# Two layers of a perceiver on one core: the second cross attention with its low query part over all 128 rows, factors one head later, and a reordered prologue

## The chip, the cores and the metric

One core of a Trainium2 chip runs the whole program in one launch. The metric is the device time of one execution in microseconds. TensorE (PE) multiplies, VectorE (DVE), ScalarE (ACT) and GpSimd (POOL) work on what it leaves, and SyncE (SP) issues all the transfers from its own queue, in order.

## The reference

The input is x, 128 queries of 256 features, and a context of 12544 rows of 256 features. The result of each step is added to x:

```python
x = x + L0_xattn(layernorm(x), ctx, ctx, mask)      # 16 heads of 16: softmax(q k^T / 4, masked) v, all 12544 keys
x = x + L0_attn(layernorm(x))                       # local window and latents, 128 tokens
x = x + L0_ffn(layernorm(x))                        # 8 experts, 2 chosen
x = x + L1_xattn(layernorm(x), ctx)                 # 16 heads of 64: keys and values from layernorm(x) and from ctx @ Wm
x = x + L1_attn(layernorm(x))                       # linear attention, 128 tokens
x = x + L1_ffn(layernorm(x))                        # 16 experts, 2 chosen
```

In the second cross attention the context's part of the keys and the values is one and the same product, ctx @ Wm (256 by 1024), with no mask.

## The kernel before, in words

**Blocks.** Both cross attentions walk over the 12544 context rows in 14 blocks of 896 (7 tiles of 128; a running softmax joins the blocks). Where a product needs more than float16, an operand is held as a high and a low half in float16, and three of the four products of halves are made. The context is loaded in float32, turned on TensorE (`context`, L1478), split by ScalarE (`leading`, L802) and VectorE (`trailing`, L993), kept in `ctxT` and stored to DRAM, from where the second attention loads it again.

**Periods.** A block is 16 periods, one for each head, and every engine runs through the same list, `Cross.period`. In a period TensorE makes the scores of head h (`scores`, L1530, and in the second attention L1538 too), VectorE takes them in with the running minimum of the negated scores (`maximum`, L1020), ScalarE makes the exponential (`exps`, L829) one period later. Between them TensorE projects one tile of values ahead of time (`project_keys`, L1490: six products of 512 columns in the second attention), turns probabilities (`turn`, L1441, heads 1, 3, 4, 6, 9, 11, 12, 14 in the second attention; the other heads are split on GpSimd and turned by DMA, `transpose_probs`, L555), and at odd heads makes the weighted product of two heads (`weighted`, L1567, 42 products). In the second attention seven value tiles fall on a half block of eight heads, and the keys are the same values turned by DMA (`transpose_keys`, L544, four transfers a half). The scores of a half's first head wait for all four.

**The ring.** Values, turned probabilities and factors all pass through three PSUM banks (`ring_full`, `ring_free`), given in the order of the list: a group can start only when VectorE has emptied the bank of the third group before it. ScalarE takes the high half out, then VectorE the low half, and that frees the bank.

**The factors.** When a block's maximum has moved, the sums so far have to be rescaled. GpSimd takes the difference of the shifts, ScalarE its exponential (L849), TensorE turns it (`per_row`, L1622, four turns for a half in the second attention), VectorE multiplies O by it (`rescale`, L1030), and later adds the weighted products of that half (L1061). In the list the turns stand in period 3 of a half behind value tile 5 and two groups of turned probabilities, the add in period 6 behind the probabilities; the weighted product of period 7 starts a new half in `ps_o` and waits for that add. The first attention has the turns in period 3 and the add in period 5.

**Half rows.** In the second attention a head has 64 features. The stored values have, for each head, 64 columns of the high half and 64 of the low half, so a turned key tile has the high half in 64 rows and the low half in the other 64. `q16[:, h, 0, :]` holds the high half of q twice, and its product over all 128 rows makes two of the three products. The third (low q, high k) is over 64 rows. So that it can run in the rows 64 to 127 for tiles 4 to 6 and in the rows 0 to 63 for tiles 0 to 3, the halves of tiles 4 to 6 are stored swapped (`natural_group`, `stationary`), and the two products go to two PSUM banks.

**The prologue.** VectorE's program is, in order: layer norm of x, copy of its transpose, split of the weights (L1091, L1092), the bias of the keys as a pair (L1213 to L1218), the query from its projection (L1220 to L1234, with clears of `qx` and O), the copy of the turned query (L1236), and then `cross`: the copies of the context, seven value tiles of the first half, three of the second, the keys of the first heads. TensorE's program has the same order.

Of the kernel before, what the change touches and what calls it, by code (L numbers as in the profile page):

```python
# [12 lines left out]
P = 128  # L13
D = 256
# [15 lines left out]
class Cross:  # L30
# [9 lines left out]
    def __init__(self, name, head_dim, feature_cols, masked, kept, sent, way, sem):  # L40
# [12 lines left out]
        self.ahead = 2 if kept else 3  # L53
        self.added_at = 6 if kept else 5

# [53 lines left out]
    def period(self, h, kind):  # L109
        last = kind == "final"  # L110
        keys = [("keys", x) for x in self.keys_at(h)] if h < (HEADS - 4 if last else HEADS) else []
        turned = [("probs", h - 2, r) for r in range(2)] if h - 2 < HEADS and not (kind == "first" and h < 2) \
            and (h - 2) % HEADS not in self.sent else []
        new = self.natural_at(h) if h < HEADS else None
        nat = [("natural", *new[:2])] if new and not (last and new[2]) else []
        factors = [("factors", h // 8 - 1)] if h % 8 == 3 and not (kind == "first" and h == 3) else []
        return keys + nat + turned + factors + ([] if last else self.context_at(h))
# [68 lines left out]
def perceiver(nc, a, out):  # L186
    ctx = ExitStack()
    with ctx:
# [209 lines left out]
        def natural_group(L, slot, t, part):  # L398

            swapped = L is L1 and t >= SPLIT  # L400
            return half_of_keys(L, slot, (t,)).rearrange("p (h part d) -> p h part d", part=2,
                                                         d=L.dv)[:, :, 1 - part if swapped else part, :]

        def stationary(L, slot, t, head, parts):

            at = (head % 8 + (8 if L is L0 else 0)) * 2 * L.dv
            first, n = parts.start, parts.stop - parts.start
            if L is L1 and t >= SPLIT:
                first = 1 - first
            return half_of_keys(L, slot, (t,))[:, at + first * L.dv:at + (first + n) * L.dv]  # L410
# [82 lines left out]
        def _(sp):  # L493
# [64 lines left out]
            def masked_block(b, m, kind):  # L558

                if kind != "final":  # L560
                    if kind != "first":
                        sp.wait_ge(L0.negmax, b * HEADS)
                        sp.sem_inc(sp_asked, 1)
                    mask_load(b + 1, (m + 1) % 3)
# [106 lines left out]
        def _(pool):  # L671
# [28 lines left out]
            def mask_convert(b, m):  # L700
# [4 lines left out]
                                   ALU.mult).then_inc(mask_ready, 1)  # L705

            after(pool, "headmask")
            mask_convert(0, 0)
# [74 lines left out]
        def _(act):  # L783
# [48 lines left out]
            def period(L, b, m, h, kind):  # L832
                groups = L.period(h, kind)
                exps(L, b, m, h - 1, kind)
                for g in groups:
# [6 lines left out]
                    if g[0] == "natural":  # L842
                        half, t, following = L.natural_at(h)
                        natural(L, L.slot(m, half + 2 * following), half, t, L.at(b, g))
                if h % 8 == 2 and not (kind == "first" and h == 2):

# [116 lines left out]
        def _(dve):  # L963
# [108 lines left out]
            def cross(L):  # L1072
                context(L, [(g, L.at_first(g), i + 1) for i, g in enumerate(L.context_groups())])
                if not L.crossbar:
                    first_values(L, range(TILES))
                for t in range(L.ahead):
# [120 lines left out]
            def add_projection(tag, src, bias_row=None):  # L1197
                after(dve, tag)
                if bias_row is not None:
# [5 lines left out]
            layernorm("x0", X[:, :], xn[:, :])  # L1205
            take("x0.xT", xT[:, :, :], ps_ring[:, 0:D].rearrange("p (c n) -> p c n", c=DC))
            arrived(dve, "x0")
            after(dve, "x0.q")
            split_weights([(w[:, :, q * P:(q + 1) * P], q * D + v * P, P)
                           for q in range(2) for v, w in enumerate((wk0, wv0))]).then_inc(stage("x0.w16"), 1)  # L1210

            after(dve, "ident")
            link(dve.memset(bk16[:, :], 0.0))  # L1213
            link(dve.tensor_scalar(bk16[0:2, :], bkf[:, 0:D], WSCALE, None, ALU.mult))
            link(dve.scalar_tensor_tensor(out=bkf[:, D:2 * D], in0=bkf[:, 0:D], scalar=WSCALE, in1=bk16[0:2, :],
                                          op0=ALU.mult, op1=ALU.subtract))
            link(dve.tensor_scalar(bkf[:, 2 * D:3 * D], bk16[0:2, :], ident[0:2, 0:1], None, ALU.mult))
            dve.scalar_tensor_tensor(out=bk16[0:2, :], in0=bkf[:, D:2 * D], scalar=ident[0:2, 1:2],  # L1218
                                     in1=bkf[:, 2 * D:3 * D], op0=ALU.mult, op1=ALU.add).then_inc(stage("x0.bk"), 1)
            link(dve.tensor_tensor(qn[:, 0:D], ps_o[:, 0:D], rows[:, BQ0, :], ALU.add))  # L1220
            link(dve.tensor_scalar(qn[:, 0:D], qn[:, 0:D], -0.25, None, ALU.mult))
            link(dve.tensor_copy(qhi[:, 0:D], qn[:, 0:D]))
            link(dve.tensor_tensor(qlo[:, 0:D], qn[:, 0:D], qhi[:, 0:D], ALU.subtract))
            link(dve.memset(qx[:, 0:2048], 0.0))

            view = qx[:, 0:2048].rearrange("p (pair s copy s2 part d) -> p pair s copy s2 part d",
                                           pair=8, s=2, copy=2, s2=2, part=2)
            for i, part_of_q in enumerate((qhi, qlo)):
                q4 = part_of_q[:, 0:D].rearrange("p (pair s d) -> p pair s d", pair=8, s=2)
                for s_ in range(2):  # L1230
                    for part in range(2):
                        ins = dve.tensor_copy(view[:, :, s_, i, s_, part, :], q4[:, :, s_, :])
            link(ins)
            dve.memset(O[:, :], 0.0).then_inc(stage("x0.qx"), 1)  # L1234
            after(dve, "x0.qxT")
# [126 lines left out]
            for i in range(2):  # L1362
                heads = slice(8 * i, 8 * i + 8)
                after(dve, f"x1.hi{i}")
                ins = dve.tensor_tensor(q16[:, heads, 1, :], q_self[:, heads, :], q16[:, heads, 0, :], ALU.subtract)
            ins.then_inc(stage("x1.q16"), 1)
            after(dve, "x1.turned0")
            dve.tensor_copy(turned_self[:, 0:1024], ps_s[:, 0:1024]).then_inc(stage("x1.turned0.sb"), 1)
            first_values(L1, (4, 5, 6))
            after(dve, "x1.self_pv0")  # L1370
# [66 lines left out]
        def _(pe):  # L1437
# [74 lines left out]
            def scores(L, b, h, kind):  # L1512
# [20 lines left out]
                if L.crossbar:  # L1533

                    for r in (1, 0):
                        t0, t1 = RANGES[r]
                        rows_of = slice(64 * r, 64 * r + 64)
                        ins = pe.matmul(dst[:, t0 * P:t1 * P], q16[rows_of, h, 1, :],  # L1538
                                        kT_half[h // 8][rows_of, t0:t1, h % 8, :], start=False, stop=True)
                ins.then_inc(L.scores, 1)  # L1540
# [89 lines left out]
            def cross(L):  # L1630
                if not L.kept:
                    pe.wait_ge(L.ctx_in, 16)
                for g in L.context_groups():
                    context(L, g, L.at_first(g))
                out_of_ring(L, [L.at_first(c) for c in L.last_in_banks(L.context_groups())])
                if not L.crossbar:
                    first_values(L, range(TILES))
                for t in range(L.ahead):
# [88 lines left out]
            after(pe, "ident")  # L1727
            turn_norm("x0.xT", "x0.xn", xn)
            arrived(pe, "x0")
            after(pe, "x0.xT.sb")  # L1730
            project(ps_o[:, 0:D], lambda c: xT[:, c, :], lambda c: wq0[:, c, :]).then_inc(stage("x0.q"), 1)
            after(pe, "x0.qx")
            after(pe, "ident16")
# [3 lines left out]
            after(pe, "x0.q16")  # L1737
            after(pe, "x0.w16")
            after(pe, "x0.bk")
            after(pe, "ones16")  # L1740
            cross(L0)
# [191 lines left out]
```

## Time and profile before

Three runs: median 1616.23 us (1612.14 to 1617.9). The profiled execution took 1618.04 us, with a span of 1616.2.

| stage, us from the start | what it is |
|---|---|
| 0 to 45 | loads, layer norm, query, first context block |
| 45 to 570 | first cross attention, 14 blocks of some 38 us |
| 570 to 693 | window attention and 8 experts |
| 693 to 730 | query, own keys and values of the second cross attention |
| 730 to 1440 | second cross attention, 14 blocks of 51 to 52 us |
| 1440 to 1616 | its end, linear attention, 16 experts |

| engine | busy us | share of the span |
|---|---|---|
| PE | 1427.8 | 88% |
| DVE | 1173.2 | 73% |
| ACT | 1053.6 | 65% |
| POOL | 790.1 | 49% |

The share of busy time is a mean over stages with different limits. A matmul's duration counts the way through the array, and matmuls overlap: what a group costs is read from its start to the start of the next.

### The profile page before, as it was taken

What the parts mean: (1) busy time and instruction counts of PE and PEld (TensorE: products, weight loads), DVE (VectorE), ACT (ScalarE), POOL (GpSimd) and SP (SyncE); (2) the same over time, 40 slices, a digit from 0 to 9 for tenths busy, and PEclk for the clock granted to TensorE, in tenths of its full rate; (3) what the DMA queues carried; (4) which work ended last, traced back from release to release, by engine and by line L of the source; (5) the groups of instructions that cost most, each with busy time, mean ns of one, the idle gap of its engine ahead of it and who ended that gap; (6) DMA issues with size and microseconds to landing.
All of it is one profiled execution on the core that took longest, in us unless ns stands there. A gap on an engine that the chain in (4) does not pass through costs nothing.

```text
span 1616.2 us, 43393 instructions
## 1 busy us (share of the span) xinstructions
PE 1427.8 (88%) x17233; PEld 955.3 (59%) x17233; DVE 1173.2 (73%) x2624; ACT 1053.6 (65%) x2152; POOL 790.1 (49%) x749
## 2 busy tenths in 40 slices
PE   4888888888888866989999999999999999975899
PEld 2666666666666545864555555555555555554788
DVE  4798999989999856447777777777777777764443
ACT  1788888888888733546666666666666666651465
POOL 2688888888888830004444444444444444440000
PEclk9999999999999967999999999999999999996899
DMA  7599999999989873928888989899988989872596
GB/s 212 112 193 182 181 178 180 187 182 183 182 180 177 149 199 117 310 38 172 161 156 151 173 155 167 156 154 168 167 159 148 174 156 166 147 137 74 181 338 214
DMA packets 736508, 275.35 MB, mean 170 GB/s; under 512 B 667994, under 2 KB 725812, under 8 KB 736052
## 3 DMA queue, kind: packets, MB, share of 16 engines
q1 hardware_dynamic: 736308, 272.59, 81.9%
q8 instruction: 137, 2.24, 0.5%
q14 instruction: 63, 0.52, 0.1%
HBM read 92.57 MB, written 12.98 MB: 65 GB/s over the span
## 4 chain that ended last, share of the span: by engine, by line
PE 55%; DVE 16%; ACT 12%; issue 12%; DMA 2%; POOL 1%; SPq 1%; DVEq 0%; ACTq 0%; POOLq 0%
PE ps_ring L1490 13%; PE ps_o L1567 11%; PE ps_s L1530 5%; PE ps_o L1701 5%; DVE probsT L993 5%; PE ps_s L1538 3%; PE ps_s L1673 3%; DVE vals L993 3%; ACT vals L802 2%; PE ps_ring L1441 2%; PE ps_o L1441 2%; ACT kT L829 2%; DVE kT L1007 2%; DVE O L1061 2%; ACT probs L829 2%
## 5 line engine op out<-in xcount | busy, mean ns | idle before, releaser
L1490 PE MATMUL ps_ring<-w,ctxT 128*128 128x512 f16 (+1 forms) x1842 | 361.3, 333 | 18.9 <-DVE kT L1007 15.1
L1020 DVE CUSTOM_DVE_ANT_0 masked_s<-ps_s,pad,neg 128x896 f32<-128x896 f32 x224 | 256.8, 1147 | 78.7 <-issue 57.0
L1490 PEld LDWEIGHTS ps_ring<-w,ctxT 128*128 128x128 f16 x1842 | 160.6, 98 | 171.1 <-DVE kT L1007 26.4
L829 ACT ACTIVATE probs<-masked_s,neg 128x896 f32<-128x896 f32 x224 | 234.1, 1045 | 3.1 <-DVE neg L1020 2.7
L737 POOL CAST expert_w<-probs 128x896 f16<-128x896 f32 x112 | 104.2, 930 | 249.3 <-ACT probs L829 249.0
L802 ACT ACTIVATE vals<-ps_ring 128x256 f16<-128x256 f32 (+1 forms) x248 | 117.5, 474 | 164.7 <-PE ps_ring L1490 138.0
L739 POOL TENSOR_TENSOR expert_w<-probs,expert_w 128x896 f16<-128x896 f32 x112 | 212.1, 1894 | 9.0
L993 DVE SCALAR_TENSOR_TENSOR vals<-ps_ring,vals 128x256 f16<-128x256 f32 (+1 forms) x248 | 133.4, 538 | 69.9 <-ACT vals L802 69.0
L1567 PEld LDWEIGHTS ps_o<-probsT,vals 128*32 128x32 f16 (+1 forms) x6160 | 133.3, 104 | 55.3 <-issue 45.9
L1567 PE MATMUL ps_o<-probsT,vals 128*32 128x128 f16 (+1 forms) x6160 | 154.3, 222 | 13.0 <-DVE O L1061 6.2
L993 DVE SCALAR_TENSOR_TENSOR probsT<-ps_ring,probsT 128x384 f16<-128x384 f32 (+1 forms) x224 | 135.8, 616 | 7.8 <-ACT probsT L802 6.9
L829 ACT ACTIVATE expert_w<-masked_s,neg 128x896 f32<-128x896 f32 x112 | 116.6, 1041 | 28.7 <-DVE neg L1020 26.8
L829 ACT ACTIVATE kT<-masked_s,neg 128x896 f32<-128x896 f32 x112 | 117.0, 1044 | 21.5 <-DVE neg L1020 21.5
L1530 PE MATMUL ps_s<-expert_w,q 128*128 128x512 f16 x448 | 122.6, 355 | 1.2 <-DMA expert_w<-vals 1.2
L1530 PE MATMUL ps_s<-kT,q 128*128 128x512 f16 x448 | 122.2, 355 | 0.8 <-DVE neg L1020 0.4
L802 ACT ACTIVATE probsT<-ps_ring 128x384 f16<-128x384 f32 (+1 forms) x224 | 118.4, 543 | 3.3 <-PE ps_ring L1441 3.3
L737 POOL CAST mask_add<-probs 128x896 f16<-128x896 f32 x28 | 26.0, 930 | 171.0 <-ACT probs L829 171.0
L739 POOL TENSOR_TENSOR expert_w<-expert_w 128x896 f16<-128x896 f32 x56 | 106.1, 1894 | 4.6
L993 DVE SCALAR_TENSOR_TENSOR probsT<-ps_o,probsT 128x512 f16<-128x512 f32 (+1 forms) x168 | 103.4, 615 | 2.1 <-ACT probsT L802 2.0
L1020 DVE CUSTOM_DVE_ANT_0 masked_s<-ps_s,mask_add,neg 128x896 f32<-128x896 f32 x80 | 91.7, 1148 | 3.5 <-issue 3.1
L1701 PE MATMUL ps_o<-expert_w,q 128*128 128x256 f32 x384 | 88.5, 383 | 5.2 <-ACT q L897 4.1
L802 ACT ACTIVATE probsT<-ps_o 128x512 f16<-128x512 f32 (+1 forms) x168 | 91.5, 545 | 1.6 <-PE ps_o L1441 0.6
(359 smaller groups left out, 2834.2 us busy)
## 6 DMA issues: line engine op xcount, KB each, us to landing
expert_w<-in_L_ffn_W_dram SPq DMA_DIRECT2D x32, 1024.0 KB, 6.1
third<-in_ctx_dram SPq DMA_DIRECT2D x14, 896.0 KB, 6.2
kept_ctxT<-ctxT SPq DMA_DIRECT2D x14, 896.0 KB, 4.9
expert_w<-in_L_ffn_W_in_dram SPq DMA_DIRECT2D x8, 1024.0 KB, 6.6
expert_w<-in_L_ffn_W_out_dram SPq DMA_DIRECT2D x8, 1024.0 KB, 7.2
ctxT<-kept_ctxT SPq DMA_DIRECT2D x14, 512.0 KB, 5.3
ctxT<-kept_ctxT SPq DMA_DIRECT2D x14, 384.0 KB, 4.2
probsT<-expert_w SPq DMA_TRANSPOSE x168, 4.5
```

Source lines behind the costliest of these rows:

```text
L737: pool.tensor_copy(hi, whole(L, h)).then_inc(L.lead, 1)
L739: pool.tensor_tensor(lo, whole(L, h), hi, ALU.subtract).then_inc(L.split, 1)
L802: act.activation(dst, src, ACT.Copy, scale=scale).then_inc(L.high, 1)
L829: act.activation(whole(L, k), masked_s[:, k % 2, :], ACT.Exp, bias=neg[:, m if h >= 0 else (m + 2) % 3, k:k + 1], scale=-1.0, accum_out=ro ...
L993: dve.scalar_tensor_tensor(out=dst, in0=src, scalar=scale, in1=lead, op0=ALU.mult, op1=ALU.subtract).then_inc(L.ring_free[bank], 1)
L1020: dve.tensor_tensor_reduce(masked_s[:, n, :], ps_s[:, 1024 * n:1024 * n + BLK], added, 1.0 if L.masked else -1.0, neg[:, (m + 2) % 3, h:h ...
L1441: ins = pe.transpose(dst[:, t * P:(t + 1) * P], src[:, t * P:(t + 1) * P], ident[:, :])
L1490: ins = pe.matmul(dst, ctxT[:, x, c, t * P:(t + 1) * P], w16[:, c, y, half * w:(half + 1) * w], start=i == 0, stop=i == len(passes) - 1 an ...
L1530: ins = pe.matmul(dst[:, t0 * P:t1 * P], q16[:, h, 0, :], kT_half[h // 8][:, t0:t1, h % 8, :] if L.crossbar else kT[:, x % 4, t0 * P:t1 * ...
L1538: ins = pe.matmul(dst[:, t0 * P:t1 * P], q16[rows_of, h, 1, :], kT_half[h // 8][rows_of, t0:t1, h % 8, :], start=False, stop=True)
L1567: ins = pe.matmul(ps_o[k * L.width:(k + 1) * L.width, start:start + P], stationary(L, L.slot(m, half), t, head, v), probsT[:, head % L.slo ...
L1701: ins = pe.matmul(ps_o[:, (n % 2) * 512:(n % 2) * 512 + D], hT[:, n % 2, m, :], wout[:, e % 2, m, :], start=m == 0, stop=m == HT - 1)
```

## The change

1. `natural_group` and `stationary` no longer swap the halves of tiles 4 to 6. The rows 64 to 127 of the low part of q are zero, and the low part's two products run over all 128 rows.
2. In the second attention `factors_at` is 4 (it was a fixed 3 for both) and `added_at` is 5 (it was 6). ScalarE's exponential of the shift goes to the period before the factors.
3. In the prologue of the first attention TensorE and VectorE deal with the context as soon as it is there, before the projection of q; then come the bias, the split of the weights, the query, and beside it the seven value tiles of the first half; only three value tiles and the keys are left behind the turned query. Three clears go from VectorE to GpSimd, with a stage of their own, and SP waits for the first mask before it loads the second.

```diff
-        self.added_at = 6 if kept else 5
+        self.added_at = 5
+        self.factors_at = 4 if kept else 3
...
-        factors = [("factors", h // 8 - 1)] if h % 8 == 3 and not (kind == "first" and h == 3) else []
+        factors = [("factors", h // 8 - 1)] if h % 8 == self.factors_at and not (kind == "first" and h < 8) else []
...
-            swapped = L is L1 and t >= SPLIT
             return half_of_keys(L, slot, (t,)).rearrange("p (h part d) -> p h part d", part=2,
-                                                         d=L.dv)[:, :, 1 - part if swapped else part, :]
+                                                         d=L.dv)[:, :, part, :]
...
-            if L is L1 and t >= SPLIT:
-                first = 1 - first
...
-                    if kind != "first":
+                    if kind == "first":
+                        sp.wait_ge(mask_ready, 1)
+                    else:
                         sp.wait_ge(L0.negmax, b * HEADS)
-                        sp.sem_inc(sp_asked, 1)
+                    sp.sem_inc(sp_asked, 1)
                     mask_load(b + 1, (m + 1) % 3)
...
+            pool.memset(bk16[:, :], 0.0)
+            pool.memset(qx[:, 0:2048], 0.0)
+            pool.memset(O[:, :], 0.0).then_inc(stage("x0.cleared"), 1)
             after(pool, "headmask")
             mask_convert(0, 0)
...
-                if h % 8 == 2 and not (kind == "first" and h == 2):
+                if h % 8 == L.factors_at - 1 and not (kind == "first" and h < 8):
...
             layernorm("x0", X[:, :], xn[:, :])
-            take("x0.xT", xT[:, :, :], ps_ring[:, 0:D].rearrange("p (c n) -> p c n", c=DC))
+            take("x0.xT", xT[:, :, :], ps_s[:, 1024:1024 + D].rearrange("p (c n) -> p c n", c=DC))
+            context(L0, [(g, L0.at_first(g), i + 1) for i, g in enumerate(L0.context_groups())])
             arrived(dve, "x0")
-            after(dve, "x0.q")
-            split_weights([(w[:, :, q * P:(q + 1) * P], q * D + v * P, P)
-                           for q in range(2) for v, w in enumerate((wk0, wv0))]).then_inc(stage("x0.w16"), 1)
-
-            after(dve, "ident")
-            link(dve.memset(bk16[:, :], 0.0))
+            after(dve, "x0.cleared")
...
+            split_weights([(w[:, :, q * P:(q + 1) * P], q * D + v * P, P)
+                           for q in range(2) for v, w in enumerate((wk0, wv0))]).then_inc(stage("x0.w16"), 1)
+            after(dve, "x0.q")
...
-            link(ins)
-            dve.memset(O[:, :], 0.0).then_inc(stage("x0.qx"), 1)
+            ins.then_inc(stage("x0.qx"), 1)
+            first_values(L0, range(TILES))
...
-                ins = dve.tensor_tensor(q16[:, heads, 1, :], q_self[:, heads, :], q16[:, heads, 0, :], ALU.subtract)
-            ins.then_inc(stage("x1.q16"), 1)
+                ins = dve.tensor_tensor(q16[0:64, heads, 1, :], q_self[0:64, heads, :], q16[0:64, heads, 0, :], ALU.subtract)
             after(dve, "x1.turned0")
             dve.tensor_copy(turned_self[:, 0:1024], ps_s[:, 0:1024]).then_inc(stage("x1.turned0.sb"), 1)
+            dve.memset(q16[64:128, :, 1, :], 0.0).then_inc(stage("x1.q16"), 1)
...
-                    for r in (1, 0):
-                        t0, t1 = RANGES[r]
-                        rows_of = slice(64 * r, 64 * r + 64)
-                        ins = pe.matmul(dst[:, t0 * P:t1 * P], q16[rows_of, h, 1, :],
-                                        kT_half[h // 8][rows_of, t0:t1, h % 8, :], start=False, stop=True)
+                    for t0, t1 in RANGES:
+                        ins = pe.matmul(dst[:, t0 * P:t1 * P], q16[:, h, 1, :], kT_half[h // 8][:, t0:t1, h % 8, :],
+                                        start=False, stop=True)
...
-            turn_norm("x0.xT", "x0.xn", xn)
+            after(pe, "x0.xn")
+            turn(xn, ps_s[:, 1024:1024 + D], DC).then_inc(stage("x0.xT"), 1)
+            pe.wait_ge(L0.ctx_in, 16)
+            for g in L0.context_groups():
+                context(L0, g, L0.at_first(g))
             arrived(pe, "x0")
             after(pe, "x0.xT.sb")
             project(ps_o[:, 0:D], lambda c: xT[:, c, :], lambda c: wq0[:, c, :]).then_inc(stage("x0.q"), 1)
+            out_of_ring(L0, [L0.at_first(c) for c in L0.last_in_banks(L0.context_groups())])
...
+            first_values(L0, range(TILES))
             after(pe, "x0.qx")
             after(pe, "ident16")
```

The lines that `cross` loses on VectorE and on TensorE are those that the prologue gains.

## Rows read from the trace of the kernel before

**Rows 1.** Windows: stretch, its us, busy us (instructions) by engine, clock, DMA share, GB/s
```profile
11.00:31.40 20.40, 7.43 (x35) 5.50 (x36) 11.97 (x34) 2.17 (x4) 4.76 (x33) 1.00 0.63 172
90.00:570.00 480.00, 425.50 (x6679) 311.56 (x6680) 435.47 (x1078) 407.65 (x847) 405.72 (x352) 0.99 0.93 178
730.00:1440.00 710.00, 679.66 (x7440) 380.09 (x7439) 527.29 (x1132) 456.13 (x881) 324.46 (x300) 1.00 0.89 159
984.40:1010.40 26.00, 24.97 (x276) 14.00 (x277) 19.24 (x42) 16.62 (x33) 11.80 (x11) 1.00 0.98 178
```

**Rows 2.** Chain of waits over the start: start us, us, what
```profile
10.95 2.09 PE ps_o L1447 x4
...
25.71 1.13 PE ps_o L1478 x4
...
31.39 1.44 PE ps_ring L1490 x6
...
45.21 0.55 PE ps_s L1530 x2
```

**Rows 3.** The start: a DMA issue's us to landing, then timeline rows (start us, us)
```profile
third<-in_ctx_dram SPq DMA_DIRECT2D x1, 896.0 KB, 5.4
...
16.06 0.28 DVE L1214 TENSOR_SCALAR bk<-bkf 2x256 f16<-2x256 f32 x1
...
17.61 0.40 DVE L1220 TENSOR_TENSOR masked_s<-ps_o,rows 128x256 f32<-128x256 f32 x1
...
40.22 0.83 PE L1490 MATMUL ps_o<-w,ctxT 128*128 128x256 f16 x6 [0.93 <-DVE vals L993]
```

**Rows 4.** Timeline of a half block of the second attention, parts
```profile
994.90 0.62 ACT L849 ACTIVATE factors<-shift 128x512 f32<-128x512 f32 x1
...
996.31 0.93 PE L1441 MATMUL ps_ring<-ident,probs 128*128 128x128 f32 x7
...
997.98 0.63 PE L1622 MATMUL ps_o<-ident,factors 128*128 128x128 f32 x4 [0.74 <-DVE vals L993]
...
999.83 0.55 PE L1530 MATMUL ps_s<-expert_w,q 128*128 128x512 f16 x2
1000.32 0.39 PE L1538 MATMUL ps_s<-expert_w,q 64*128 64x384 f16 x2
1000.64 1.47 PE L1490 MATMUL ps_ring<-w,ctxT 128*128 128x512 f16 x6
...
1003.65 1.36 PE L1567 MATMUL ps_o<-probsT,third 128*64 128x128 f16 x42
...
1005.07 0.55 DVE L993 SCALAR_TENSOR_TENSOR probsT<-ps_o,probsT 128x384 f16<-128x384 f32 x1
...
1007.89 0.69 DVE L993 SCALAR_TENSOR_TENSOR third<-ps_ring,third 128x512 f16<-128x512 f32 x1 [0.87 <-ACT third L802]
...
1008.64 1.47 PE L1490 MATMUL ps_ring<-w,ctxT 128*128 128x512 f16 x6
...
1009.56 0.68 DVE L1061 TENSOR_TENSOR O<-O,ps_o 128x512 f32<-128x512 f32 x1
...
1010.38 1.36 PE L1567 MATMUL ps_o<-probsT,vals 128*64 128x128 f16 x42 [0.28 <-DVE O L1061]
```

**Rows 5.** Waits of TensorE, 730 to 1440: us in total, times, longest us
```profile
PE ps_o L1567 <- DVE O L1061: 8.4, 26, 1.5
```

**Rows 6.** First and last of 26 factor turns 25.97 us apart
```profile
764.27 0.63 PE L1622 MATMUL ps_ring<-ident,factors 128*128 128x128 f32 x4 [0.74 <-DVE vals L993]
...
1413.44 0.63 PE L1622 MATMUL ps_o<-ident,factors 128*128 128x128 f32 x4 [0.74 <-DVE third L993]
```

**Rows 7.** Line L1538: idle us before it, times
```profile
  issue: 83.0, 224
```

**Rows 8.** Line L544, 1004 to 1006 us: us from issue to landing
```profile
DMA to landing us min/median/max: 3.2/3.2/3.2
```

**Rows 9.** Timeline in the prologue of the second attention
```profile
722.46 1.29 DVE L993 SCALAR_TENSOR_TENSOR third<-ps_ring,third 128x512 f16<-128x512 f32 x2 [0.90 <-ACT third L802]
```

More of the change, by code:

```diff
@@ L1072, in cross @@
             def cross(L):
-                context(L, [(g, L.at_first(g), i + 1) for i, g in enumerate(L.context_groups())])
-                if not L.crossbar:
-                    first_values(L, range(TILES))
                 for t in range(L.ahead):
@@ L1216, in _ @@
                                           op0=ALU.mult, op1=ALU.subtract))
+            after(dve, "ident")
             link(dve.tensor_scalar(bkf[:, 2 * D:3 * D], bk16[0:2, :], ident[0:2, 0:1], None, ALU.mult))
@@ L1223, in _ @@
             link(dve.tensor_tensor(qlo[:, 0:D], qn[:, 0:D], qhi[:, 0:D], ALU.subtract))
-            link(dve.memset(qx[:, 0:2048], 0.0))
             view = qx[:, 0:2048].rearrange("p (pair s copy s2 part d) -> p pair s copy s2 part d",
@@ L1630, in cross @@
             def cross(L):
[L1631 to L1637, printed above, removed]
                 for t in range(L.ahead):
@@ L1731, in _ @@
             project(ps_o[:, 0:D], lambda c: xT[:, c, :], lambda c: wq0[:, c, :]).then_inc(stage("x0.q"), 1)
+            out_of_ring(L0, [L0.at_first(c) for c in L0.last_in_banks(L0.context_groups())])
+            after(pe, "ones16")
+            after(pe, "x0.bk")
+            after(pe, "x0.w16")
+            first_values(L0, range(TILES))
             after(pe, "x0.qx")
@@ L1737, in _ @@
             after(pe, "x0.q16")
-            after(pe, "x0.w16")
-            after(pe, "x0.bk")
-            after(pe, "ones16")
             cross(L0)
```

## The prediction

> **What bounds the kernel now.** The stage windows come first [rows 1]. From 730 to 1440 us, the second cross attention, TensorE is busy 679.7 of 710 us, VectorE 527, ScalarE 456, at a granted clock of 1.00: TensorE sets the pace. In the first cross attention (90 to 570) VectorE and TensorE are close (435 and 426 of 480), and the steady part of it is not edited. Between 11 and 31 us nearly nobody works: TensorE 7.4 of 20.4 us. Next the chain of waits over the start [rows 2]: the projection of q runs when its weights have landed (10.95), a long VectorE row follows (13.14 to 22.5), then the query turns and one copy, and only at 25.71 does the first transpose of the context begin, though that context landed at 1.24 + 5.4 = 6.6 us [rows 3]. Scores start at 45.21. Last the timeline of one half block (8 heads) of the second attention [rows 4]. It repeats exactly: the factor turns stand 25.97 us apart from 764.27 to 1413.44, 25 intervals [rows 6]. In a half TensorE stops twice. Before the factor turns it has ended its transposes at about 997.08 (996.31 + 0.77, the step from 1007.06 to 1007.83) and starts again at 997.98: 0.90 us, until VectorE has freed the ring bank of value tile 5. Before the first weighted product of the next half it ends the values at 1009.94 (1008.64 + 1.30, the step from 1000.64 to 1001.94) and starts at 1010.38: 0.44 us, until VectorE's add into O (9.56 + 0.68 = 1010.24). The wait list has the second 26 times [rows 5], and the first as often.
>
> **1. Score products.** A head now issues two full-row products (896 columns), then two half-row ones [rows 4]. From start to start: 0.49 us to the half rows (999.83, 1000.32), 0.32 for those (to 1000.64), together 0.81, alike in the eight heads within 0.01. The six full-row value products stream 3072 columns in 1.30 us (1000.64 to 1001.94), 0.424 ns a column. 896 columns are then 0.38, so 0.11 of the 0.49 is lost at the change of shape; the weight load row shows it, idle 83.0 us before 224 heads [rows 7]. The half rows stream side by side: 0.32 is less than the 0.38 of one after the other. New: four full-row products, 1792 columns, 0.76. Gain 0.81 - 0.76 = 0.05 a head, 0.4 a half. Bounds: 0 (the 0.11 stays in another place and takes 0.06 more than it gives) and 0.9 a half (0.11 a head). I take 0.4, the nearest row being value products of the same shape. VectorE sees scores some 0.05 us later (0.92 after the start now).
>
> The Trainium skill ("TensorEngine Tiling (Array Packing)", When to Use Tiling and Key Properties) advises row tiling for a contraction of 64 or less, as different tiles run in parallel, and says that a change of tiling mode drains the engine. It gives the drain no price; by its parallel tiles alone this edit would lose 0.38 - 0.21 = 0.17 us a head, some +38 us for 224 heads. The rows price the drain at 0.11 on the way in and as much on the way out (0.32 against 0.21 for 512 columns), 0.22 against 0.17, and so the trace speaks for the edit.
>
> **2. Factors one head later.** In each half the four factor turns move from period 3 to period 4, behind value tile 6. Where they stood, the weighted product follows the transposes at once: it reads probabilities turned long before. 0.90 gone. In the new place the bank they want is the one of the transposes of period 3, freed by VectorE at about 998.9 in old time and wanted two microseconds later. ScalarE's exponential of the shift (0.62) [rows 4] also moves one period, from 994.90 to behind the period's two copies; it must be there before the turns, and is by about 1.7 us. Nothing queued behind it on ScalarE waits: ScalarE is busy 456 of 710. What is late next is VectorE: the rescale of O (0.68) now stands between value tile 6 and the maximum of head 5.
>
> **3. Add into O one head earlier.** It moves from period 6 (1009.56) to the end of period 5 [rows 4]. It waits there for the weighted product of period 5, which ends at 1003.65 + 1.36 = 1005.01, before VectorE ends its copies (1005.07 + 0.55 = 1005.62): no idle time. The 0.44 goes. But behind it in VectorE's queue stand the maximum of head 6 and value tile 0, and value tile 1 on TensorE waits for that tile's bank. Now they just fit: value tile 0 ends at 1007.89 + 0.69 = 1008.58 and value tile 1 starts at 1008.64. New, counted from the start of scores 5: VectorE ends tile 6 at 1.0, the rescale at 1.7, the maximum (1.15 + 0.09) at 2.95, two copies (1.16, from 1004.46 to 1005.62) at 4.15, the add at 4.85, the maximum of head 6 at 6.1, value tile 0 at 6.8, and the bank is free 0.14 later, 6.95. TensorE gets there after scores 0.76, transposes 0.84, weighted 1.35, scores 0.76, values 1.30, transposes 0.77, scores 0.76: 6.54. A new stall of 0.4 us, and by the same lateness 0.1 at value tile 3. Bounds: 0 and 1.3 a half, the latter if add and rescale (1.37) both stand in front of TensorE in full.
>
> Sum of a half: 0.90 + 0.44 + 0.4 - 0.5 = 1.24, so 24.7 for 25.97. 26 halves: 32 us. Bounds: 0.90 + 0.44 + 0 - 1.3 = 0.04, and 0.90 + 0.44 + 0.9 = 2.24; near the row of the steady 1.34 of stalls plus 0.4 it would be 1.74, the most I believe in. Swapped tiles only change addresses: 0.
>
> **DMA cover.** The DMA engines are busy 0.89 of this stage and would be at 0.93, as in the first attention now [rows 1]. The last transpose of the keys is issued at 1004.65 and lands 3.2 us later [rows 8], 3.8 us before the scores at 1011.68 that need it. The half shrinks by 1.3, so it stays hidden; if it did not, each half would be back at what the transposes take, some 23 us.
>
> **4. Prologue.** Its rows are in [rows 2, 3]. SP: the new wait for the mask costs nothing, the mask being converted at 11.3; the second context load moves from 30.10 to behind the last weight load (22.2), is in by 29.3 at worst and wanted about 2 us after the first scores. GpSimd takes three clears (VectorE's O clear is 0.91); it waits idle for the mask until 7.96 and is free from 3.7. TensorE: the context turns start at 6.7 instead of 25.71 and take with their copies 5.55 us (to 30.70 + 0.55): 12.3. The projection of q (2.1) lies beside this, 11.2 to 13.3. VectorE then: bias rows 1.6 (16.06 to 17.67), split of the weights 2.75 (13.14 to 15.89): 16.7, and TensorE starts the first seven value tiles there instead of at 31.39. Four of them take 1.39 and three 0.71, as now: it ends the seventh 7.7 us after its start, 24.4. Beside them VectorE does q (1.55 and 0.91 and gaps 2.6): 19.3, just when it must free the first bank (wanted at 20.9). Query turns 1.0 (16 at the fast rate; 1.9 at the slow), copy 1.23, latency 0.4: 27.0. From the last value tiles to the scores it is 45.21 - 40.22 = 5.0: 32.0. Gain 13.2. Bounds: 9 (all tiles and turns at the slow rate, 2.0 + 0.9, and one more microsecond of each wait) and 14.
>
> **5. Edges.** In the second attention's own prologue the new clear of half of q (as 128x1024 words at most 0.9 us) stands before three value copies that wait for ScalarE until 722.46; VectorE is free at 721.57 (0.90 idle before it): 0.1 lost, at most 1 [rows 9]. In the tail the turns wait for the shift (2.58 us) and the last weighted product for the DMA of the last head (1451.53); both keep that release: 0. Together I take 0.
>
> **Total.** 13.2 + 32 = 45 us off. The profiled execution took 1618.0 (span 1616.2), 1.8 above the median of 1616.2; 1618.0 - 45 = 1573, and the same off the median gives 1571. I say 1571.
>
> **Rivals.**
> A, forecast: 1571, own range 1562 to 1583. Chance 0.58.
> B, VectorE becomes the bound in the second attention: the rescale and the add stand in line in front of two maxima, and TensorE waits 1.3 instead of 0.5. For: value tile 0 now comes in with 0.06 us to spare. Against: VectorE is busy only 19.2 of 26 us a half [rows 1]. Gain a half 0.4, total 10 + 13: 1593. Chance 0.2.
> C, no new stall: 1.74 a half, 45 + 13: 1558. For: VectorE's idle time lets it catch up. Chance 0.14.
> D, slower. The second pair of products accumulates into the banks of the first; if each waited for the first to have ended, a head would cost two pairs at 0.55 (the row of a pair) = 1.10 for 0.81. That is 0.29 x 224 = +65, less 1.34 x 26 = 35 and 13: +17, 1633. It decides from 1.02 us a head on, where 0.21 x 224 eats the 48. Against: six value products go into one bank 0.217 us apart. Chance 0.03.
> E, no net change: the keys' transposes come in late and hold each half at 26, and the prologue's gain is lost because the first block waits for its context. Against: the 3.8 us of slack. Chance 0.05.
>
> **Numbers.** A, B and C are faster: 0.92 and a part of E: 0.93. Same 0.03, slower 0.04. Two kernels measured like this can be told apart from about 0.3% (5 us) on. Range: A, B and C with their size errors, 1553 to 1598.
>
> **What will show it.** The factor turns 24.7 us apart (B: 25.6, C: 24.2); no idle time at the factor turns and at the weighted product after the add, and a short wait for VectorE's value copies at value tile 1; scores to next product 0.76 us; first scores at 32 us; keys landing before the scores. Wrong if a score group takes over 0.81, if the weighted products wait for DMA, or if the turns stay over 25.5 us apart.

## The result, and the profile after

The changed kernel takes 1565.9 us (median of 4 runs, 1560.25 to 1567.37) against 1616.64 for the kernel before beside it: a ratio of 0.9685, 95% interval 0.9654 to 0.9715, 51 us off. The forecast was 1571. The profiled execution took 1560.25 (span 1558.5): 57.8 us less than the profiled one of before, which was at the upper end of its runs as this one was at the lower end of its own. The stretches with the expert layers, which the change hardly touches, vary by 4 to 5 us between executions (below), so the steps are checked by stages and not by totals.

Windows of the changed kernel, with the columns of [rows 1]; the stages have moved to the left:

```profile
75.00:550.00 475.00, 421.78 (x6632) 309.25 (x6632) 433.59 (x1070) 406.15 (x844) 402.94 (x349) 1.00 0.93 179
...
720.00:1385.00 665.00, 662.14 (x7463) 415.62 (x7463) 526.82 (x1129) 460.72 (x880) 326.85 (x301) 1.00 0.99 170
```

In the second cross attention TensorE is now busy 99.6% of the time (95.7% before), with the same work for the other engines pushed into less time. The factor turns, for [rows 6], now without a wait:

```profile
752.53 0.60 PE L1619 MATMUL ps_ring<-ident,factors 128*128 128x128 f32 x4
...
1361.42 0.60 PE L1619 MATMUL ps_ring<-ident,factors 128*128 128x128 f32 x4
```

That is 25 intervals of 24.35 us, one of them 0.14 us longer. A half block has lost 1.62 us, and 26 of them 42.1. The end of the stage, where `per_row` turns the reciprocals of the softmax sums, has gone from 1454.76 to 1397.79 us, and its first scores from 730.0 to 716.2: 43.2 us within the stage.

The waits of TensorE, 720 to 1385 us, have no row left of the pattern of [rows 5]; the longest are single ones:

```profile
PE ps_s L1529 <- DMA expert_w<-vals: 1.4, 1, 1.4
PE ps_ring L1489 <- DVE vals L996: 0.7, 1, 0.7
```

The timeline of one half from head 5 on, for [rows 4]:

```profile
971.82 0.60 PE L1619 MATMUL ps_ring<-ident,factors 128*128 128x128 f32 x4
...
972.25 0.54 PE L1529 MATMUL ps_s<-expert_w,q 128*128 128x512 f16 x2
...
972.63 0.54 PE L1535 MATMUL ps_s<-expert_w,q 128*128 128x512 f16 x2
...
973.01 0.60 PE L1440 MATMUL ps_ring<-ident,kT 128*128 128x128 f32 x4
...
973.25 0.68 DVE L1033 TENSOR_TENSOR O<-O,ps_ring 128x512 f32<-128x512 f32 x1
...
973.86 1.15 DVE L1023 CUSTOM_DVE_ANT_0 masked_s<-ps_s,pad,neg 128x896 f32<-128x896 f32 x1
...
974.93 0.69 DVE L996 SCALAR_TENSOR_TENSOR probsT<-ps_ring,probsT 128x512 f16<-128x512 f32 x1
...
976.00 0.68 DVE L1064 TENSOR_TENSOR O<-O,ps_o 128x512 f32<-128x512 f32 x1
...
978.06 0.69 DVE L996 SCALAR_TENSOR_TENSOR third<-ps_ring,third 128x512 f16<-128x512 f32 x1 [0.19 <-ACT third L805]
...
978.80 0.98 PEld L1489 LDWEIGHTS ps_ring<-w,ctxT 128*128 128x128 f16 x6 [0.33 <-DVE third L996]
978.81 1.47 PE L1489 MATMUL ps_ring<-w,ctxT 128*128 128x512 f16 x6
```

The score group takes 0.76 us from start to start (972.25, 972.63, 973.01). The add (976.00) follows the copies with no idle time, and value tile 1 starts (978.81) 6.56 us after scores 5. By its own work TensorE gets there after 6.50, the moment at which VectorE ends value tile 0 (978.06 + 0.69 = 978.75): the tile is 0.06 us late. VectorE had stood idle for 0.19 us in front of that copy, waiting for ScalarE's; in the kernel before it was 0.87 [rows 4], so the add of 0.68 has gone into that idle time.

The chain of waits over the start, for [rows 2]:

```profile
7.54 0.87 PE ps_o L1477 x4
...
17.10 1.44 PE ps_ring L1489 x6
...
26.20 0.83 PE ps_o L1489 x6
...
31.19 0.55 PE ps_s L1529 x2
```

First scores at 31.19 for 45.21: 14.0 us.

### The profile page after: what moved, and what is told of

Same layout as the page of the kernel before. It is cut to its first block, busy times and chain, and to the rows that moved or that the text cites. A ratio compares the mean times of both kernels' runs of the same rounds, so it can differ in the third digit from the quotient of the medians.

```text
span 1558.5 us, 43396 instructions
## 1 busy us (share of the span) xinstructions
PE 1407.4 (90%) x17233; PEld 987.9 (63%) x17233; DVE 1174.6 (75%) x2622; ACT 1059.2 (68%) x2152; POOL 793.8 (51%) x752
## 4 chain that ended last, share of the span: by engine, by line
PE 63%; DVE 12%; issue 11%; ACT 6%; DMA 3%; POOL 3%; SPq 1%; DVEq 0%; POOLq 0%; ACTq 0%
PE ps_ring L1489 14%; PE ps_o L1564 11%; PE ps_s L1529 7%; PE ps_o L1691 5%; PE ps_s L1535 5%; PE ps_ring L1440 3%; PE ps_o L1489 3%; DVE probsT L996 3%; PE ps_s L1663 3%; PE ps_o L1440 2%; DVE kT L1010 2%; PE ps_s L1446 1%; POOL expert_w L742 1%; DVE vals L996 1%; PE ps_o L1446 1%
## 5 line engine op out<-in xcount | busy, mean ns | idle before, releaser
L1489 PE MATMUL ps_ring<-w,ctxT 128*128 128x512 f16 (+1 forms) x1758 | 339.8, 330 | 20.5 <-DVE kT L1010 15.0
L805 ACT ACTIVATE vals<-ps_ring 128x256 f16<-128x256 f32 (+1 forms) x239 | 112.3, 470 | 129.6 <-PE ps_ring L1489 98.5
L996 DVE SCALAR_TENSOR_TENSOR vals<-ps_ring,vals 128x256 f16<-128x256 f32 (+1 forms) x239 | 127.2, 532 | 46.3 <-ACT vals L805 44.5
L1529 PE MATMUL ps_s<-expert_w,q 128*128 128x512 f16 x448 | 122.5, 355 | 2.0 <-DMA expert_w<-vals 1.4
L1535 PE MATMUL ps_s<-expert_w,q 128*128 128x512 f16 x448 | 121.4, 352 | 0.0
L1489 PE MATMUL ps_o<-w,ctxT 128*128 128x256 f16 (+1 forms) x594 | 109.5, 321 | 1.4 <-DVE q L1235 1.3
```

The costliest lines, as they stand in the source:

```text
L805: act.activation(dst, src, ACT.Copy, scale=scale).then_inc(L.high, 1)
L996: dve.scalar_tensor_tensor(out=dst, in0=src, scalar=scale, in1=lead, op0=ALU.mult, op1=ALU.subtract).then_inc(L.ring_free[bank], 1)
L1489: ins = pe.matmul(dst, ctxT[:, x, c, t * P:(t + 1) * P], w16[:, c, y, half * w:(half + 1) * w], start=i == 0, stop=i == len(passes) - 1 an ...
L1529: ins = pe.matmul(dst[:, t0 * P:t1 * P], q16[:, h, 0, :], kT_half[h // 8][:, t0:t1, h % 8, :] if L.crossbar else kT[:, x % 4, t0 * P:t1 * ...
L1535: ins = pe.matmul(dst[:, t0 * P:t1 * P], q16[:, h, 1, :], kT_half[h // 8][:, t0:t1, h % 8, :], start=False, stop=True)
```

## The experiments

**e1: part 1 undone in the changed kernel.**

```diff
-                    for t0, t1 in RANGES:
-                        ins = pe.matmul(dst[:, t0 * P:t1 * P], q16[:, h, 1, :], kT_half[h // 8][:, t0:t1, h % 8, :],
-                                        start=False, stop=True)
+                    for r in (1, 0):
...
```

The swap of tiles 4 to 6 and the low half of q over all rows come back with it.

> The changed kernel with part 1 undone (halves swapped, half-row products side by side as before). Theory: each of the three parts takes its own piece out of a half block, and TensorE sets the pace, so a score group takes 0.81 us for 0.76 and a half 24.35 + 8 x 0.05 = 24.75 us: about +11 us on the whole. Rival: VectorE or the DMA engines (busy 0.99 of this stage in the changed kernel) set the pace now, so the half stays at 24.35 to 24.45 and the time within 3 us.

1570.4 us (1566.7 to 1575.0), 0.9711 of before (0.9687 to 0.9735); 24.69 us a half. The half rows cost 0.34 a half, near the theory's 0.40 and not the rival's 0.1 at most; the median moved by 4.5 us only, where 11 were expected (see What is left). The group of head 5 takes 0.79 (0.47 and 0.32) for 0.76, those of the other heads 0.80 to 0.82:

```profile
972.76 0.54 PE L1532 MATMUL ps_s<-expert_w,q 128*128 128x512 f16 x2
973.23 0.39 PE L1540 MATMUL ps_s<-expert_w,q 64*128 64x384 f16 x2
973.55 0.66 PE L1443 MATMUL ps_ring<-ident,kT 128*128 128x128 f32 x4
```

**e2: factor turns back in period 3.**

```diff
-        self.factors_at = 4 if kept else 3
+        self.factors_at = 3
```

> The changed kernel with the factor turns back in period 3 of a half (second attention), the add left in period 5. Theory: the stall of 0.9 us before the turns is back in every half, 25.25 us, +24 us on the whole. Rival: the time was won by the earlier add and TensorE's slack covers the turns: below 24.6 us a half, under +7 us.

1587.2 us (1584.3 to 1590.9), 0.9818 (0.9794 to 0.9842); 25.28 us a half, 0.93 more, as the theory had it. The wait is back in each half:

```profile
980.24 0.63 PE L1619 MATMUL ps_o<-ident,factors 128*128 128x128 f32 x4 [0.74 <-DVE vals L996]
```

**e3: the add back in period 6.**

```diff
-        self.added_at = 5
+        self.added_at = 6 if kept else 5
```

> The changed kernel with the add into O back in period 6. Theory: the stall of 0.44 us before the first weighted product of a half is back, 24.8 us a half, +12 us on the whole. Rival: as the rescale now comes later too, the add is late by more than before, and the stall is 0.8 us or more: 25.15, +21 us.

1573.2 us (1571.4 to 1575.2), 0.9727 (0.9711 to 0.9743); 24.70 us a half, 0.35 more, the theory's kind and a fifth less than its 0.44. The later rescale made it no worse. The 0.44 had counted value tile 1 with 1.30 us; a value tile that starts as its bank is freed takes 1.40 (978.81 to 980.21 without the stall, and value tile 3 of the kernel before, 1015.37 to 1016.77), so of the 0.44 only 0.34 was the wait for the add. TensorE's waits show the old row, to the digit that of [rows 5]:

```profile
PE ps_o L1564 <- DVE O L1064: 8.4, 26, 1.5
```

The three undone parts sum to 0.34 + 0.93 + 0.35 = 1.62 us a half, which is what the half has lost: they add up.

**e4: the three parts of the second attention with the old prologue.** The edit is the whole prologue part of the change, undone.

> The kernel before with the three edits of the second attention and the prologue as it was. Theory: the first scores are back at 45.2 us for 31.2 and nothing else changes: +14 us. Rival: part of the 14 us is given back in the first attention (its first block waits for the second context block, or its DMA queue is behind), then the whole moves by less than 10 us.

1578.1 us (1576.9 to 1580.0), 0.9758 (0.9743 to 0.9773), 12 above the changed kernel. First scores at 46.0, and from there to the turns of the reciprocals 541.9 us (587.85), with the new prologue 541.7 (572.93 less 31.19): nothing of it is given back beyond the scatter of that stretch, 540.0 to 543.0 over all the profiled executions.

**e5: part 1 alone in the kernel before.** The same diff as for e1, the other way.

> The kernel before with part 1 alone (full-row low products, no swap). Theory: TensorE sets the pace between the two stalls of a half, and only the score group of head 7 lies in front of a stall that hangs on VectorE, so 7 of 8 heads bring their 0.045 us: 25.65 us a half for 25.97, -8 us on the whole. Rival: the stalls take up what TensorE saves, 25.97 a half and no change.

1608.7 us (1603.6 to 1611.2), 0.995 (0.9937 to 0.9963): 8.6 less. A half takes 25.62, 0.34 less than before. So TensorE's saving comes through between the stalls, and both stalls stayed: 26 waits of 0.74 at the factor turns, and 26 on the add with 8.4 us in all, as in [rows 5].

**e6: the low products over 64 rows, both in the same rows.**

```diff
-                        ins = pe.matmul(dst[:, t0 * P:t1 * P], q16[:, h, 1, :], kT_half[h // 8][:, t0:t1, h % 8, :],
+                        ins = pe.matmul(dst[:, t0 * P:t1 * P], q16[0:64, h, 1, :], kT_half[h // 8][0:64, t0:t1, h % 8, :],
```

> The changed kernel with the low products over the rows 0 to 63 alone, both in the same rows, one after the other. Theory: a score group costs its columns (1792, 0.76 us) and 0.11 for each change of shape, two a head: 0.97 to 0.98, 26.1 us a half, +45 us on the whole. Rival: the 0.11 us is no price of the shape but of the second weight load, and the full-row form pays it too: then 0.76 as in the changed kernel and no change in time.

1601.6 us (one run), 25.93 us a half: 1.58 more than the full rows, 0.20 a head. In its timeline the group takes 0.96:

```profile
1005.89 0.54 PE L1529 MATMUL ps_s<-expert_w,q 128*128 128x512 f16 x2
1006.37 0.55 PE L1535 MATMUL ps_s<-expert_w,q 64*128 64x512 f16 x2
1006.85 1.47 PE L1489 MATMUL ps_ring<-w,ctxT 128*128 128x512 f16 x6
```

The same 1792 columns stream as with full rows, in 0.96 for 0.76: two changes of shape at 0.10 each, where the prediction had read 0.11. The rival, that a second weight load costs it, is out: with full rows the second pair has its own loads and the group takes 0.76.

**e7: the seven value tiles behind the turned query.** `first_values(L0, range(TILES))` goes behind `x0.q16` on TensorE and behind the copy of q on VectorE.

> The changed kernel with the seven first value tiles behind the turned query again, the context turns still first. Theory: what the context turns bring stays (5.5 us and the end of the wait), and what is lost is the query's chain beside the tiles: first scores at 36 us for 31.2, +5. Rival: the tiles were hidden anyway by the split of the weights, and the first scores stay within 1 us of 31.2.

1569.9 us (one run). First scores at 36.1, 4.9 later. Of the 14.0 us the tiles beside the query's chain bring 4.9. The other 9.1 belong to the rest of the new order (context first, clears on GpSimd), which was not taken apart.

**e8: one more VectorE operation behind the add.**

```diff
+                    if L is L1:
+                        link(dve.tensor_tensor(outputs, outputs, outputs, ALU.max))
```

> The changed kernel with one more VectorE operation (a maximum of O with itself, 512 columns, some 0.7 us) right behind the add, in every half of the second attention. Theory: value tile 1 starts 0.06 us after its bank is free, so nearly all of it lands on TensorE: 25.0 us a half for 24.35, +17 us. Rival: VectorE has slack (20 of 24.35 us busy) and takes it up: under 24.5 us a half, under +4.

1588.4 us (one run), 25.22 us a half, 0.87 more, nearer to the theory (25.0) than to the rival. The operation took 1.12 us (0.7 expected) and puts off the next maximum by 1.15, and TensorE waits at value tile 1, where the prediction had its new stall:

```profile
1014.32 0.39 PE L1491 MATMUL ps_ring<-w,ctxT 128*128 128x512 f16 x1 [0.77 <-DVE vals L996]
```

Of 1.15 us, 0.87 reach the end. The rest, 0.28, goes mostly into the 0.19 us of idle time that VectorE has in front of value tile 0 in the changed kernel.

**e9: next to no context loads in the second attention.**

```diff
-                cols = slice(r * 512, BLK if r else 512)
+                cols = slice(r * 512, r * 512 + 16 if b else BLK if r else 512)
```

> The changed kernel with the context loads of the second attention cut to 16 of their columns from the second block on: nearly all blocks then project the first block's context, and 0.9 MB less is moved for each block. Theory: the DMA engines, busy 0.99 of this stage, set nothing, since the keys land before their scores: a half stays at 24.35 us and the time within 2 us, with a DMA share of some 0.85. Rival: they are the pace, or slow the stage: below 24.2 us a half, 4 us or more off.

1562.0 us (one run), 24.35 us a half, DMA share 0.94 between 740 and 1380 us (0.99 in the changed kernel). Taking this load off gives no time, as the theory had it. The share fell less than to the expected 0.85: the whole run moved 263.9 MB for 275.4, but in as many packets (736.5 thousand both times), most of them under 512 bytes. That these are the transposes' was not broken down.

**e10: factor turns one period later in the first attention too.**

```diff
-        self.factors_at = 4 if kept else 3
+        self.factors_at = 4
```

> The changed kernel with the factor turns one period later in the first attention as well (24.35 us halves of the second untouched). Theory: the first attention is held by VectorE's and ScalarE's chains; the turns wait there only 3.9 us in 14 blocks for VectorE, so a block of 38.17 us moves by -0.3 to +0.3: within 4 us. Rival: the place counts there as in the second attention: 0.5 us or more off a block, -7 us.

1565.3 us (1559.6 to 1566.2), 0.9697 (0.9681 to 0.9713), not to be told from the changed kernel. Two turns of the same half stand 38.16 us apart (310.06, 348.22), as before. TensorE's wait at the turns (3.9 us in all) is gone there, and somewhat more has appeared elsewhere: the waits of its key turns for VectorE's values are 22.6 us in all for 17.9.

**e11: GpSimd's three clears at the start of its program.**

```diff
+            pool.memset(bvcol[:, :], 0.0).then_inc(stage("bvcol"), 1)
+            pool.memset(bk16[:, :], 0.0)
+            pool.memset(qx[:, 0:2048], 0.0)
+            pool.memset(O[:, :], 0.0).then_inc(stage("x0.cleared"), 1)
             link(pool.memset(ident[:, :], 0.0))
...
```

> The changed kernel with GpSimd's three clears moved to the very start of its program, before VectorE has any work. Theory: VectorE's normalisation of x (2.42 us for 0.41 before) ends when GpSimd's clears end, 6.6 us, because the two engines hinder each other there; with the clears over by 3.8 it takes 0.41 again, and the context turns start when the context lands, 6.7 for 7.3, the first scores at 30.6. Rival: the 2.42 us has another cause (the landing DMAs) and stays, first scores at 31.2.

The clear of `bvcol` is moved with them. 1559.3 us (one run). The normalisation of x takes 0.46 us and the first scores come at 30.80, 0.4 earlier. Timelines, first the changed kernel:

```profile
3.89 1.81 POOL L708 MEMSET probsT<- 128x2048 f16 x1
...
4.32 2.42 DVE L981 TENSOR_SCALAR xn<-X,meanvar,sd 128x256 f32<-128x256 f32 x1
5.64 0.95 POOL L709 MEMSET O<- 128x1024 f32 x1
```

then e11:

```profile
4.27 0.46 DVE L981 TENSOR_SCALAR xn<-X,meanvar,sd 128x256 f32<-128x256 f32 x1
...
6.86 1.11 PE L1477 MATMUL ps_o<-ident,third 128*128 128x128 f32 x4 [1.33 <-DMA third<-in_ctx_dram]
```

Behind the clears the context's landing is the next limit, so most of the 2 us was covered: the context turns start at 6.86 for 7.34.

**e12: e11, and the first half's weights told of by themselves.**

```diff
+            for q in range(2):
+                split_weights([...]).then_inc(stage(("x0.w16", "x0.w16b")[q]), 1)
...
+            after(pe, "x0.w16b")
             cross(L0)
```

> The last one, and TensorE told of the weights of the first half (which the seven first value tiles need) two pairs of VectorE operations earlier than of the second half. Theory: in the changed kernel TensorE stands idle for 3.6 us before 17.10 until the whole split is done; the first tiles start 1.3 us earlier and the first scores come at 29.2 to 29.5, about 2 us off the changed kernel, 0.1%. Rival: the query's chain on VectorE holds the turns instead, and no more than 0.3 us is won.

1563.2 us (1560.1 to 1566.8), 0.9663 (0.9645 to 0.9682), which can't be told from the changed kernel. The theory was wrong, and the rival had only its size: nothing is won. The first tile does start at 15.15 for 16.72 in e11, but the first scores come at 32.46, 1.7 later than in e11:

```profile
15.15 1.44 PE L1490 MATMUL ps_ring<-w,ctxT 128*128 128x256 f16 x6 [2.01 <-DVE w L1092]
...
19.13 1.46 PE L1490 MATMUL ps_ring<-w,ctxT 128*128 128x256 f16 x6 [1.04 <-DVE vals L996]
...
23.26 1.22 PE L1490 MATMUL ps_ring<-w,ctxT 128*128 128x256 f16 x6
24.37 0.82 PE L1490 MATMUL ps_o<-w,ctxT 128*128 128x256 f16 x6
```

The early start only leads to a wait of 1.04 us, because VectorE is with the query until 18.65 and frees no bank; and the tiles go on at the slow of TensorE's two rates (1.39 us from start to start) until the sixth, which takes 1.11, and the seventh 0.71; in the changed kernel and in e11 it is the third that takes 1.14 and the fourth 0.72. One profiled execution shows it, so it is not settled whether the pause is the cause. No version here beats the changed kernel beyond the measurement.

## Why the prediction was right

- **Bottleneck.** TensorE sets the pace in the second attention, with two stalls a half: right, and e2 and e3 put one stall back each.
- **Score products** (0.4 a half): 0.34 by e1 and by e5. Six of a half's eight score groups save 0.04 us, and the product behind them 0.01 or more. The two in front of value tiles 1 and 3 save nothing: before and after it is 0.81 us from their start to the tile's, because the tile starts when its bank is freed. The price of the change of shape, 0.11, is 0.10 in e6. The rule of the Trainium skill ("TensorEngine Tiling (Array Packing)", Key Properties), that tiles run in parallel, brings no gain in this kernel: 26 half blocks became 9 us faster by giving the tiles up. Its sentence that a change of mode needs a drain agrees with e6. Parallel tiles still beat serial half rows, 0.79 to 0.82 against 0.96.
- **Factors later** (0.90): 0.93. **Add earlier** (0.44): 0.35, as 0.10 of it was the value tile's own time (e3).
- **The new stall** (-0.5): the step that was mis-sized. Value tiles 1 and 3 each start 0.06 us late for 0.02 before, and those 0.04 are what the shorter scores in front of them had saved. Two readings were wrong. The prediction let VectorE spend 1.24 us on each maximum (1.15 + 0.09). From the start of a maximum to the next operation it is 1.07 (973.86 to 974.93), and was in the kernel before (1003.39 to 1004.46): the records of neighbouring operations overlap. From scores 5 to the end of the copies the prediction had 4.15 us and the trace has 3.75, to the bank's release 6.95 and 6.50. And "now they just fit" did not mean that VectorE was out of time: its copy of value tile 0 had waited 0.87 us for ScalarE's, as its row in [rows 4] says, and that idle time took the add in. What stands in front of value tile 1 is the chain values, ScalarE's copy, VectorE's copy, the same before and after; e8 shows how little more it bears.
- **The total.** A half lost 1.62 us and not 1.24, the 26 halves 42 us and not 32. That lies between case A (24.7 us a half) and case C (24.2, no new stall). Of the two, C had the mechanism right, that VectorE's idle time takes up the add. 1571 came within some 5 us of the median because the medians moved by 51 us, where the stages moved by 57: that part is luck (see What is left).
- **DMA cover.** The last key transpose of a half is issued at 975.29 and lands 4.0 us later, 2.2 us before the scores at 981.50 (3.8 before the change), at a share of 0.99 (0.93 forecast). It stays hidden, and in e9 a lighter load brought nothing.
- **Prologue** (13.2): 14.0. First value tile at 17.10 (16.7 forecast), first scores at 31.19 (32.0). Two errors work against each other: the context turns began 0.6 late (7.34) behind VectorE's normalisation, which GpSimd's clears held up (2.42 us for 0.41, unforeseen, e11), and TensorE became fast within the third tile, not the fifth, so that the seventh ended at 23.8 (24.4 forecast). The prediction called the clears free because GpSimd was idle; it did not ask whom they disturb.
- **Edges.** The stage of the second attention gained 1.1 us outside the 26 halves, and the 542 us of the first attention (first scores to the turns of the reciprocals) stayed within 0.2.
- **Rival D** (1.10 us a head): the second pair starts 0.38 after the first in the same banks, so nothing waits.

**What is left.** By the profiles 14.0 + 43.2 = 57.2 of the 57.8; by the medians only 51. The undone parts show the same: e1, e2 and e3 stand 4.5, 21.3 and 7.3 us above the changed kernel by the medians, and 8.9, 24.1 and 9.1 by 26 halves. The changed kernel was profiled in the fastest of its four executions, and the other three took 5 to 7 us more; where, no trace shows. The layers in between can scatter by as much: from the turns of the reciprocals of the first attention to the first scores of the second, nearly the same code in all, the profiled executions took 142.9 us (before), 143.3 (after), and over all fourteen from 141.7 (e11) to 146.9 (e12); from the end of the second attention to the end of the program 159.0 (e2) to 163.3 (e3). What makes them vary was not tested.

## What to carry to other kernels

In a stream of full-row products, half-row products side by side pay only if what they save in columns is more than two changes of shape (here 0.17 us against 0.20 to 0.22); 64 rows of zeros can be cheaper. When products in order share a ring of banks, put a group that waits for the slowest reader behind one that doesn't, and undo each part alone to see whether the gains add. An operation's share of a dense queue is its start to the next start, not its duration and tail; and before calling a queue full, look at the idle time printed in front of its operations.

## What the runs showed of the hardware that was not expected

- VectorE's normalisation of 256 columns from SBUF took 2.42 us beside GpSimd's clears and 0.46 without them, and ended 0.15 us after the last clear did. In e7 it began 0.15 us earlier (4.17), took 2.56 and ended at the same time: it was held until the clears were over. VectorE's operations with an input in PSUM, beside GpSimd's conversion of the mask (7.98 to 11.20), took 0.69 (9.06) and 0.55 (9.67), as the same ones did behind it (11.59, 12.20). By the Trainium skill ("GPSIMD Engine Reference", § 1. Specifications) the two engines share SBUF interfaces, with contention for VectorE's instructions in a 2-port performance mode or with two SBUF inputs. The trace agrees that there is such contention; whether this operation is of either kind no run here shows.
- A share of 0.99 of the DMA engines was no sign of a bound: taking most of 0.9 MB a block off them left the half at 24.35 us (at a share of 0.94).
- TensorE went from the slow to the fast rate in the third value tile after a pause of 3.6 us in one case (17.10 on), and in the sixth after a start 1.6 us earlier than in e11 with a pause of 1.04 us in it (e12). In the changed kernel the granted clock was 0.50 (the lower level, 1.2 GHz) from 17.1 to 20.0 us and 1.00 from 20.2 to 24; the traces of e11 and e12 show 1.00 over their tiles of 1.39 us too, so there only the durations tell.
